# Cross-attention scores on two halves of the array, and two normalisations moved to ScalarE

**Profiler page.** The page is one execution under the profiler, slowest core; times in us unless marked ns, Lnnn a source line. Parts: engine busy times, 40 slices in busy tenths (PEclk is TensorE's granted clock), DMA queues, the critical chain, the costliest instruction groups (busy, mean ns, idle before and its releaser), DMA issues.

```text
span 1187.9 us, 19073 instructions
## 1 busy us (share of the span) xinstructions
PE 1150.5 (97%) x6532; PEld 593.4 (50%) x6532; DVE 1044.4 (88%) x1974; ACT 861.9 (73%) x1898; POOL 295.6 (25%) x403
## 2 busy tenths in 40 slices
PE   8999999999999999999999999989899999999997
PEld 6544333333333333333333333344467778778777
DVE  5688799999999999999999999975799899899776
ACT  4312588888888888888888888847778778777853
POOL 2124010110110111011011000023565455455431
PEclk9999899999999999999999999989999999999999
DMA  5877113561330331333144000042111121100001
GB/s 175 261 216 233 70 26 45 132 124 21 64 59 7 64 60 29 42 60 51 20 64 66 8 10 7 11 119 61 54 37 38 54 72 34 38 19 18 2 18 36
DMA packets 45920, 74.99 MB, mean 63 GB/s; under 512 B 10112, under 2 KB 23808, under 8 KB 45824
## 3 DMA queue, kind: packets, MB, share of 16 engines
q0 software_dynamic: 9648, 27.27, 13.3%
q1 hardware_dynamic: 36176, 46.50, 12.9%
HBM read 47.53 MB, written 25.69 MB: 62 GB/s over the span
## 4 chain that ended last, share of the span: by engine, by line
PE 84%; DVE 5%; ACT 4%; issue 2%; DMA 2%; POOL 1%; SPq 1%; DVEq 0%; POOLq 0%; ACTq 0%
PE ps L1410 21%; PE ps L1423 21%; PE ps L1257 16%; PE ps L1296 10%; PE ps L1599 4%; PE ps L1519 4%; PE ps L1584 2%; PE ps L1528 2%; ACT ot L715 2%; ACT prob L652 1%; PE ps L1538 1%; DVE xhat L1150 1%; DVE maxes L883 1%; PE ps L1455 1%; ACT pe_ L727 1%
## 5 line engine op out<-in xcount | busy, mean ns | idle before, releaser
L890 DVE TENSOR_REDUCE maxes<-ps 128x1 f32<-128x512 f32 x968 | 607.9, 685 | 34.9 <-PE ps L1296 18.1
L652 ACT ACTIVATE prob<-ps 128x512 f32<-128x512 f32 x1024 | 531.9, 603 | 127.4 <-PE ps L1410 125.8
L1410 PE MATMUL ps<-Qs,Ks 50*128 50x512 f32 x1024 | 377.0, 453 | 5.5 <-DVE parts L915 1.6
L1410 PEld LDWEIGHTS ps<-Qs,Ks 50*128 50x128 f32 x1024 | 168.4, 186 | 315.3 <-ACT prob L652 300.5
L1296 PE MATMUL ps<-Ks,Qs 48*128 48x512 f32 x1024 | 319.3, 431 | 2.7 <-DVE maxes L883 2.6
L1423 PE MATMUL ps<-prob,V_all 128*32 128x512 f32 x2048 | 274.6, 608 | 0.0
L1296 PEld LDWEIGHTS ps<-Ks,Qs 48*128 48x128 f32 x1024 | 166.7, 186 | 46.2 <-DVE maxes L883 15.9
L352 POOL DMA_DIRECT2D Qs<-qk_scratch x90 | 44.4, 500 | 469.1 <-PE ps L1423 468.9
L727 ACT ACTIVATE pe_<-ps,nmx 128x64 f32<-128x64 f32 x512 | 109.7, 367 | 6.3 <-DVE nmx L1069 6.3
L566 POOL TENSOR_TENSOR pe_<-pe_,rsum 128x512 f32<-128x512 f32 x64 | 66.7, 1052 | 61.2 <-DVE rsum L1086 61.2
L1599 PE MATMUL ps<-t_p,fT 128*128 128x256 f32 x512 | 76.7, 293 | 0.0
(11 more groups left out here) (120 smaller groups left out, 1247.1 us busy)
## 6 DMA issues: line engine op xcount, KB each, us to landing
qk_scratch<-parts SPq DMA_DIRECT2D x32, 512.0 KB, 5.1
Qs<-qk_scratch POOLq DMA_DIRECT2D x90, 128.0 KB, 5.2
Ks<-qk_scratch POOLq DMA_DIRECT2D x90, 128.0 KB, 7.5
o_scratch<-ot SPq DMA_DIRECT2D x128, 32.0 KB
on_raw<-o_scratch SPq DMA_DIRECT2D x8, 512.0 KB
r_raw<-r_scratch SPq DMA_DIRECT2D x16, 256.0 KB
x_in<-in_x SPq DMA_DIRECT2D x8, 512.0 KB, 4.0
out<-xo SPq DMA_DIRECT2D x8, 512.0 KB, 2.8
```

The lines of the kernel that those rows point to most:

```text
L652: act.activation(prob[:, U % 2, j // 2, j % 2, :], ps[:, ST_BANK[n], :], ACT.Exp).then_inc(exp_done, 1)
L890: dve.tensor_reduce(maxes[:, qc, j * BLK + blk, half:half + 1], ps[:, MAX_BANK["tile", t], :], AX.X, ALU.max).then_inc(max_reduced, 1)
L1410: pe.matmul(ps[:, ST_BANK[n], :], stack(Ks[g], j, ROWS, slice(kb * P, (kb + 1) * P)), stack(Qs[g], j, ROWS, slice(qc * CH, (qc + 1) * CH)) ...
```

**Old kernel.**

- median of 3 runs: 1189.93 us (1186.39 to 1192.23)
- the profiled execution's own time: 1189.87 us
- span in the trace: 1187.9 us
- mean granted clock of TensorE: 0.991 of full speed
- busy share of the span: PE 97%, DVE 88%, ACT 73%, POOL 25%

**Reference program.**

```
x = x + self_attention(layernorm(x))          # 1024 keys a head
x = x + cross_attention(layernorm(x), ctx)    # 64 keys a head
    q = query @ Wq.T + bq ; k, v = ctx @ Wk.T + bk, ctx @ Wv.T + bv
    scores = q k^T / sqrt(16) ; softmax ; @ v ; @ Wo.T + bo
x = x + ffn(layernorm(x))
    h = x @ absmean(W_fc).T ; gelu ; layernorm(h) * ln_w + ln_b ; @ absmean(W_proj).T
```

**Modification.** The scores are made for two blocks of queries at once, in two banks. Rows 0 to 63 of the array (four heads) write one bank, rows 64 to 127 (the other four) write the other, so that a bank holds two blocks x four heads x 64 keys. `kbd` keeps only four columns of heads for each half of E. The transposes and their copies to SBUF read the new order. The two applications of the normalisations, x1 (from chunk 1 on) and x2 (all chunks), move from VectorE's `tensor_scalar` to ScalarE's `activation` with a scale and a bias; GpSimd makes the bias, minus mean times rstd, with two more small operations each. `t2` and `t3` are cut in their two halves, and the order of calls is new on every engine, with a new `RING_PHASE`. In the cut diff `...` stands for what is left out; the `x2_apply` of VectorE goes as its `x1_apply` does, GpSimd's and VectorE's new orders are left out.

```diff
-RING_PHASE = (("s", 2, 0), ("q2", 1, 0), ("s", 3, 0), ("s", 4, 0), ("s", 5, 0), ("s", 6, 0), ("out", 0, 1), ("out", 1, 1),
-              ("pt", 0, 0), ("pt", 1, 0), ("t3", 0, -1), ("t3", 1, -1), ("s", 7, 0), ("pt", 2, 0), ("pt", 3, 0),
-              ("pt", 4, 0), ("val", 0, 0), ("pt", 5, 0), ("pt", 6, 0), ("t2", 0, 1), ("t2", 1, 1), ("pt", 7, 0),
-              ("q2", 0, 1), ("val", 1, 0), ("s", 0, 1), ("o2", 0, 0), ("o2", 1, 0), ("s", 1, 1))
+RING_PHASE = (("q2", 1, 0), ("s", 2, 0), ("s", 3, 0), ("s", 4, 0), ("s", 5, 0), ("out", 0, 1), ("out", 1, 1), ("pt", 0, 0),
+              ("pt", 1, 0), ("pt", 2, 0), ("t3", 0, -1), ("pt", 3, 0), ("t3", 1, -1), ("s", 6, 0), ("s", 7, 0), ("pt", 4, 0),
+              ("t2", 0, 1), ("val", 0, 0), ("t2", 1, 1), ("pt", 5, 0), ("pt", 6, 0), ("pt", 7, 0), ("q2", 0, 1), ("val", 1, 0),
+              ("s", 0, 1), ("s", 1, 1), ("o2", 0, 0), ("o2", 1, 0))
...
-        kbd = sb("kbd", [P, B, KT * 8 * CTX])
+        kbd = sb("kbd", [P, B, KT * 4 * CTX])
...
                 pool.tensor_tensor(veps[:, 0], mv[:, 0, :, 1], eps[:], ALU.add).then_inc(veps2_done, 1)
-                pool.wait_ge(veps2_done, c + 1)
+                pool.tensor_tensor(nmr[:, 0], mv[:, 0, :, 0], minus[:], ALU.mult).then_inc(veps2_done, 1)
+                pool.wait_ge(veps2_done, 2 * c + 1)
                 pool.tensor_tensor(rstd[:, 0], veps[:, 0], mhalf[:], ALU.pow).then_inc(rstd2_ready, 1)
+                pool.wait_ge(rstd2_ready, c + 1)
+                pool.wait_ge(veps2_done, 2 * c + 2)
+                pool.tensor_tensor(nmr[:, 0], nmr[:, 0], rstd[:, 0], ALU.mult).then_inc(nmr2_ready, 1)
...
-                m, blk = divmod(i, BLK)
+                m, pair, h = i // 4, i // 2 % 2, i % 2
...
-                act.activation(pT[:, m, :, blk * P:(blk + 1) * P],
-                               ps[:, BANK["pt", c, i], :].rearrange("p (r q) -> p r q", r=4), ACT.Copy).then_inc(pt_copied, 1)
+                act.activation(pT[:, m, 2 * h:2 * h + 2, pair * 2 * P:(pair + 1) * 2 * P],
+                               ps[:, BANK["pt", c, i], :].rearrange("p (r q) -> p r q", r=2), ACT.Copy).then_inc(pt_copied, 1)
...
+            def x1_apply(c):
+                if not 0 < c < NCH:
+                    return
+                act.wait_ge(nmr2_ready, c + 1)
+                act.wait_ge(t2_done, 2 * c)
+                for blk in range(BLK):
+                    i = act.activation(xn_1[:, blk, :], x1[:, blk, :], ACT.Identity, scale=rstd[:, 0, blk:blk + 1],
+                                       bias=nmr[:, 0, blk:blk + 1])
+                i.then_inc(xn2_ready, 1)
...
+            def x2_apply(c):
+                if not 0 <= c < NCH:
+                    return
+                act.wait_ge(nmr3_ready, c + 1)
+                if c:
+                    act.wait_ge(t3_done, 2 * c)
+                for blk in range(BLK):
+                    i = act.activation(xn_2[:, blk, :], x2[:, blk, :], ACT.Identity, scale=rstd[:, 1, blk:blk + 1],
+                                       bias=nmr[:, 1, blk:blk + 1])
+                i.then_inc(xn3_ready, 1)
...
             for c in range(-2, NCH):
+                c_exp(c, 1)
                 ft_high(c - 2, 0)
+                q2_copy(c, 1)
                 ft_high(c - 2, 1)
-                c_exp(c, 1)
-                q2_copy(c, 1)
+                c_exp(c, 2)
+                c_exp(c, 3)
                 ft_high(c - 2, 2)
-                c_exp(c, 2)
                 ft_high(c - 2, 3)
-                c_exp(c, 3)
                 c_exp(c, 4)
+                c_exp(c, 5)
                 ft_high(c - 2, 4)
+                x2_apply(c - 1)
                 ft_high(c - 2, 5)
-                c_exp(c, 5)
-                c_exp(c, 6)
                 pt_copy(c, 0)
                 pt_copy(c, 1)
+                x3_high(c - 1, 0)
+                pt_copy(c, 2)
                 ft_high(c - 2, 6)
                 ft_high(c - 2, 7)
-                x3_high(c - 1, 0)
+                pt_copy(c, 3)
                 x3_high(c - 1, 1)
-                pt_copy(c, 2)
-                pt_copy(c, 3)
+                if c >= 0:
+                    x1_apply(c + 1)
+                c_exp(c, 6)
                 c_exp(c, 7)
                 gelu(c - 1, 0)
+                pt_copy(c, 4)
                 gelu(c - 1, 1)
-                pt_copy(c, 4)
+                if c >= 0:
+                    t2_copy(c + 1, 0)
                 o2_copy(c, 0)
+                if c >= 0:
+                    t2_copy(c + 1, 1)
                 pt_copy(c, 5)
                 pt_copy(c, 6)
-                if c >= 0:
-                    t2_copy(c + 1, 0)
-                    t2_copy(c + 1, 1)
                 pt_copy(c, 7)
                 gelu(c - 1, 2)
                 gelu(c - 1, 3)
...
-            def x1_apply(c):
-                if not 0 <= c < NCH:
-                    return
-                dve.wait_ge(rstd2_ready, c + 1)
-                if c:
-                    dve.wait_ge(t2_done, 2 * c)
...
-                for h in range(8):
-                    i = dve.tensor_scalar(kbd[:, :, (m * 8 + h) * CTX:(m * 8 + h + 1) * CTX], src, b_k2[:, m:m + 1], head_mask[:, h:h + 1],
+                for h in range(4):
+                    i = dve.tensor_scalar(kbd[:, :, (m * 4 + h) * CTX:(m * 4 + h + 1) * CTX], src, b_k2[:, m:m + 1], head_mask[:, h:h + 1],
...
-            def x_scores(c, i):
-                if not 0 <= c < NCH:
-                    return
-                m, blk = divmod(i, BLK)
+            def x_scores(c, t):
+                if not 0 <= c < NCH:
+                    return
+                m, pair = divmod(t, 2)
                 pe.wait_ge(q2_copied, 2 * c + m + 1)
-                r = x_bank("s", c, i)
-                pe.matmul(ps[:, r, :], q2T[:, m, blk * P:(blk + 1) * P], kbd[:, c // QC, m * 8 * CTX:(m + 1) * 8 * CTX],
-                          start=True, stop=True).then_inc(s_done, 1)
+                r = [x_bank("s", c, 2 * t + h) for h in range(2)]
+                for k in range(2):
+                    blk = 2 * pair + k
+                    for h in range(2):
+                        rows = slice(h * STRIP, (h + 1) * STRIP)
+                        i = pe.matmul(ps[:, r[h], k * 4 * CTX:(k + 1) * 4 * CTX], q2T[rows, m, blk * P:(blk + 1) * P],
+                                      kbd[rows, c // QC, m * 4 * CTX:(m + 1) * 4 * CTX], start=True, stop=True)
+                        if k == 1:
+                            i.then_inc(s_done, 1)
 
             def x_pT(c, i):
                 if not 0 <= c < NCH:
                     return
                 pe.wait_ge(p_ready, 8 * c + i + 1)
                 r = x_bank("pt", c, i)
-                for pr in range(4):
-                    n = pe.transpose(ps[:, r, pr * P:(pr + 1) * P], pe_[:, i, pr * P:(pr + 1) * P], ident[:])
+                for pr in range(2):
+                    for k in range(2):
+                        n = pe.transpose(ps[:, r, (2 * pr + k) * P:(2 * pr + k + 1) * P],
+                                         pe_[:, i, (2 * k + pr) * P:(2 * k + pr + 1) * P], ident[:])
                 n.then_inc(pt_done, 1)
...
             for c in range(-2, NCH):
                 f_transpose(c - 2, 0)
                 f_transpose(c - 2, 1)
+                q2(c, 1)
+                x_scores(c, 1)
                 x_scores(c, 2)
-                q2(c, 1)
+                f_proj(c - 2, 0)
                 f_transpose(c - 2, 2)
-                f_proj(c - 2, 0)
-                x_scores(c, 3)
+                f_proj(c - 2, 1)
                 f_transpose(c - 2, 3)
-                x_scores(c, 4)
-                f_proj(c - 2, 1)
-                x_scores(c, 5)
-                x_scores(c, 6)
-                f_transpose(c - 2, 4)
-                f_proj(c - 2, 2)
-                f_transpose(c - 2, 5)
-                f_proj(c - 2, 3)
                 if c >= 0:
                     out_proj(c + 1, 0)
                     out_proj(c + 1, 1)
+                f_transpose(c - 2, 4)
+                f_proj(c - 2, 2)
+                f_proj(c - 2, 3)
+                f_transpose(c - 2, 5)
                 x_pT(c, 0)
+                x_pT(c, 1)
+                x_pT(c, 2)
+                f_proj(c - 2, 4)
                 f_transpose(c - 2, 6)
-                f_proj(c - 2, 4)
-                x_pT(c, 1)
+                t3(c - 1, 0)
+                x_pT(c, 3)
+                f_transpose(c - 2, 7)
                 f_proj(c - 2, 5)
-                f_transpose(c - 2, 7)
-                t3(c - 1)
-                x_scores(c, 7)
-                x_pT(c, 2)
+                t3(c - 1, 1)
+                x_scores(c, 3)
                 f_proj(c - 2, 6)
-                x_pT(c, 3)
                 f_proj(c - 2, 7)
+                x_pT(c, 4)
+                if c >= 0:
+                    t2(c + 1, 0)
                 fc(c - 1, 0)
-                x_pT(c, 4)
+                x_values(c, 0)
                 fc(c - 1, 1)
-                x_values(c, 0)
```

(137 more changed lines are left out.)

**Outcome.** New time over old: 0.9942, so faster.

The changed kernel takes 1182.08 us (median of 13 runs, 1178.45 to 1187.83) against 1189.93 us (13 runs). The ratio is 0.9942, interval 0.9928 to 0.9956: faster by 0.6%. The time lies in the forecast range of 1161 to 1184 us, near its slow end; the gain is 7.9 us where 17 were forecast.

The account below looks back on a forecast made before the run. The prediction took TensorE to set the pace: six steady phases x 2.5 us = 15, plus 3 to 4 us from the first phases and the rest, less a few in new waits, about 17 us off 1189.9: 1173 us, range 1161 to 1184.

Parts of the forecast that it names:

- TensorE set the pace before: Steady stretches of the last stage: TensorE busy 39.7 of every 40 us, phases 43.7 us apart.
- what the scores save: Score products on TensorE: about 2.5 us less a chunk, between 1.7 and 3.4, from 6.9 us for eight tiles.
- halves fully side by side: Score products on both array halves: full overlap halves the columns streamed and saves 3.4 us a chunk.
- weight loads one after the other: Score products: 32 loads a chunk for 16, at 0.16 us each, take 5.2 us; the saving is 1.7 us.
- The bound by serial loads: Score products: 32 weight loads in sequence take 5.2 us a chunk, limiting the saving to 1.7 us.
- less a few in new waits: Whole stage: a few us lost to new waits, likelier with two banks of four held at once for scores.
- the case in which the kernel ends slower: Steady phases: VectorE and ScalarE waits add 1 or 2 us more than saved; 1200 us; slower by over 0.5%: 0.06.
- the likeliest case: Whole kernel: about 17 us off 1189.9, so 1173 us; chance of faster by over 0.5%: 0.87.
- is off the steady path: VectorE in steady phases: busy 36.6 of 40 us, not on the path; the normalisations take 5.5 us a phase from it.
- the opening phases: First two phases, 800 to 880 us: TensorE idles 8 us behind the slowed normalisation; perhaps 3 us come back.
- ScalarE has room for 3 us more: ScalarE in steady phases: busy 30.8 of 40 us, with room for some 3 us more.

**Why the prediction had the direction right and the size of the gain wrong.**

**The forecast was faster, by 17 us; measured is 7.9 us (1189.93 to 1182.08 us, ratio 0.9942).** The main cause of the gain is the scores in two halves: with them alone put back over the whole array the kernel took 1191.61 us, 9.5 us more (halves with the old orders of calls were not run). The main cause of its small size is that GpSimd's two long operations of a phase (`onT` and `x_b`, 2.4 us each) run at the same time as two of VectorE's four xhat (the application of the feed-forward normalisation), which then take 2.85 and 2.70 us for 0.8, and that these stand in the chain that now sets the phase: with the two operations moved a few calls forward, and nothing else touched, the phase fell from 42.76 to 40.98 us and the kernel to 1175.59 us.

**Right: TensorE set the pace before, and the scores are on its path.** It was busy 43.44 of the 43.72 us of a phase.

**Right: what the scores save.** The prediction put a chunk's scores between 3.4 us less (halves fully side by side) and 1.7 us less (weight loads one after the other), and took 2.5. Two pairs of tiles take 2.00 us where one took 1.72, so a chunk saves about 2.9 us; TensorE's work in an undisturbed phase fell by 2.4 us (43.31 to 40.90). The bound by serial loads was not at work: 32 loads of 186 ns each, 6.0 us in sum, occupy 2.8 us, so they overlap. (The 0.16 us a load in the prediction was already a share of overlapping loads; one lasted 189 ns in the row it was read from, so loads strictly one after the other would have left a saving of under 1 us.) "TensorEngine Tiling (Array Packing)" in the Trainium skill, section "Key Properties", says that different tiles of the array can load weights and multiply in parallel; the trace agrees, with those 2.8 us.

**Wrong, the step that failed: "less a few in new waits".** The sum took six phases at the full 2.5 us and set a few us for waits over the whole stage. The waits are 1.5 us of idle TensorE in each of four phases, and with the stretched work around them 1.8 us (42.76 against 40.98), 7 us in all. Such a phase became 1.0 us shorter, not 2.5; with the one in which GpSimd's long operations are missing (43.23 to 40.90 us), the five comparable phases gave 6.3 us. These 7 us and the 3.3 us lost at the end account for about the 9 us by which the forecast was off. The prediction named the way in which this happens, chains through VectorE and ScalarE at 90% busy, but kept it for the case in which the kernel ends slower, instead of putting part of it into the likeliest case.

**Wrong: that VectorE "is off the steady path".** That held only while TensorE had 43.4 us of work. The row of the x1 normalisation, 1096 ns a block against 410 for x2's same operation, already showed what GpSimd does to such an instruction, and the prediction used it only for the opening phases. Taking that normalisation off VectorE, with GpSimd's calls in their new order, did not remove the collision: it passed from an instruction with slack to a second xhat, on which the gelu, q2's copy and the next transposes wait. The same two GpSimd operations moved in the kernel before left its time at 1189.32 us (ratio 0.9998), though there the opening phases lost 4.7 us while the steady ones gained 0.5 us each. "SBUF — State Buffer" in the Trainium skill, section "SBUF: two separate sides", says that VectorE and GpSimd share one pair of ports under an exclusive lock, which VectorE needs in a two-port mode or with two inputs in SBUF, and that whichever starts first holds it for its whole instruction while the other is blocked. The trace agrees: both long xhat were issued during the GpSimd operation and ended 0.55 us after it.

**Right: ScalarE has room for 3 us more.** Its work rose by 3.1 us a phase and costs no time that shows in the steady phases: the kernel with GpSimd's operations moved has the same 37 us of it in a phase that TensorE fills completely. Back on VectorE, at the places tried and with the long xhat still there, the two normalisations made the kernel 1205.11 us.

**Half right: the opening phases.** 3 us were expected from the slowed x1 normalisation and 2.0 measured. Of TensorE's waits from 800 to 880 us in the kernel before only one of 0.9 us ended with that normalisation; most ended with ScalarE's exponentials, so that it was the source is not shown. Another 3.1 us ahead of these phases in the profiled execution are scatter: a load landed at another time, and the GpSimd operation behind it was held up or not.

**Missed: the drain.** The last phase and the drain (what is left once no new chunk comes in) became 3.3 us longer. With the last x2 normalisation alone back on VectorE they were 2.2 us shorter in the trace; the path from the last statistics to the first feed-forward product is 7.4 us before, 9.7 after, 7.7 with that edit. On ScalarE it waits for the negated product of mean and rstd, and takes 2.07 us for 1.38. About 1.0 of the 3.3 us is a granted clock of 0.51 for 2.6 us behind that longer wait, which another execution of the same code did not have; 1.1 us stay unexplained.

**What to carry to other kernels.**

When work comes off the engine that fills a phase, the new length is that of the next chain, not the old length less the saving: follow one token through the other engines of a phase, add up its steps, and compare that with what the busy engine will have left. An instruction whose mean is two or three times that of its twin in the same list may be blocked by another engine: here moving it away did not help, as the blocker hit the next one, and moving the blocker took two lines and brought 6.5 us. A phase at the edge of a loop that lacks one piece of work tells the price of that piece without a run: c = 6, which has neither of GpSimd's long operations, took 40.90 us for 42.76 after the change and 43.23 for 43.72 before it, and moving them gave phases of 40.98 and 43.23 us.

**What the runs showed of the hardware that was not expected.**

Products of 64 rows and 256 columns in float32 on the two halves of the array keep the pace even with a weight load for each: 2.00 us for 16 of them, where 8 products of 128 rows and 512 columns for the same scores take 3.44 us (two times 1.72).

GpSimd and VectorE hold each other up in both directions. At the start of the stage GpSimd's first `onT` waits for a load of reciprocals, which lands near VectorE's operation that writes `t_p`, the weights of the second feed-forward product. In the kernel before, `t_p` started first and `onT` took 3.95 us; in the changed kernel's trace `onT` started 0.19 us ahead, and `t_p` took 4.33 us. Before, then after:

```profile
788.69 2.35 DVE L1015 SCALAR_TENSOR_TENSOR t_p<-w_p,thr,Ks 128x2048 fp32r<-128x2048 f32 x1
```

```profile
789.29 3.95 POOL L522 TENSOR_TENSOR onT<-on_raw,r_raw 128x1024 f32<-128x1024 f32 x1 [144.17 <-DMA r_raw<-r_scratch]
```

```profile
790.20 4.33 DVE L1056 SCALAR_TENSOR_TENSOR t_p<-w_p,thr,Ks 128x2048 fp32r<-128x2048 f32 x1
```

```profile
790.01 2.37 POOL L528 TENSOR_TENSOR onT<-on_raw,r_raw 128x1024 f32<-128x1024 f32 x1 [143.31 <-DMA r_raw<-r_scratch]
```

In the six traces other than the changed kernel's `onT` came second, by 0.08 to 0.90 us, and took 3.65 to 4.48 us. TensorE is then idle for about 3.5 us before the first output projection, and its first eight products take 3.2 to 3.8 us; in the changed kernel's trace the idle time was 1.13 us, and they took 1.99. The stretches of those products in the kernel before and after:

```profile
793.29:797.07 3.78, 3.78 (x10) 2.59 (x10) 3.78 (x10) 0.00 (x0) 2.25 (x1) 0.50 0.57 197
```

```profile
792.40:794.40 2.00, 1.97 (x10) 1.48 (x10) 2.00 (x1) 0.33 (x1) 2.00 (x1) 1.00 0.22 49
```

The granted clock was 0.50 (the level of 1.2 GHz) after the long wait and 1.00 (2.4 GHz) after the short one: the long wait cost up to another 1.8 us. Together with the landing of the load itself (787.3 to 791.4 us) this goes far to explain why the first q2 product starts anywhere from 812.1 to 818.1 us in kernels that are nearly the same up to that point.
